# Spreading the loads and stores of a fused attention and mixture-of-experts kernel over its loop, and halving its first chunk

## The chip, the cores and the metric

The kernel runs on one core of one Trainium2 chip. The metric is the device time of one execution in microseconds (us), the median of the runs shown. Everything is fp32 except the small routing masks.

## What is computed

x has 16 batches of 256 rows of 128 numbers. One layer is computed on it: a layer norm without weights, and from its result xn both an attention with random features (no softmax over rows) and a feed-forward part in which each row goes to one of 8 experts.

```python
xn = _layernorm(x)
# attention: 16 heads of 8 numbers, 64 features for each head
q, k, v = xn @ Wq + bq, xn @ Wk + bk, xn @ Wv + bv        # split by heads
qp, kp = relu(q @ rw) + EPS, relu(k @ rw) + EPS           # 64 features a head
kv = einsum('bhsf,bhsd->bhfd', kp, v)
out = einsum('bhsf,bhfd->bhsd', qp, kv) / (qp . kp.sum(s) + EPS)
attn = out @ Wo + bo
# experts: the gate is a softmax over the best two, the row goes to the best one
e, gate = top1(xn @ wr + br)
ffn = (gelu(xn @ w1[e] + b1[e]) @ w2[e] + b2[e]) * gate
result = x + attn + ffn
```

## The kernel before

A row of x is a partition's line; a batch is K = 2 tiles of 128 rows, and a chunk is CB = 2 batches, so four tiles. There are 8 chunks (CHUNKS) and 16 batches (NBATCH). Each engine has its own program, and semaphores alone order them. There are four stages.

**Projections, chunk by chunk.** SyncE (SP) loads x. VectorE (DVE) makes the statistics of a row tile (`half_stats`, L945, `row_means`, L951). ScalarE (ACT) takes the root (`deviation`, L797), VectorE the reciprocal (`row_scale`, L957). VectorE and, from chunk 1 on, GpSimd (POOL) subtract and scale (`normalise`, L993 and L425). TensorE (PE) turns the four tiles (`turn_rows`, L505), ScalarE copies them out of PSUM (`save_xnT`, L802), TensorE multiplies by Wq and Wk over 512 columns (`project_qk`, L512 and L513) and by Wv (`project_v`, L523), and ScalarE or VectorE save the products. TensorE's order is fixed: q and k of chunk c, then the turn of chunk c + 1, then v of chunk c. Ahead of chunk 0 it turns a constant 20 times, and 4 times more after the turn of chunk 0 (`keep_warm`, L529).

**Attention, iterations 0 to 13.** Iteration i makes the key features of batch i (`k_features`, L582, which counts up `kf_ps`), the outputs of batch i - 3 (L645), a small turn (L627), the query features of batch i - 1 (L600), the projection by Wo of batch i - 4 (L657) and the key-value sums of batch i (`key_values`, L617). VectorE adds batch i - 4 to x (`residual`, L1115, which counts up `r_ready`). The routing is worked out beside it in iterations 1 to 6: `placed` reaches 2 in iteration 4 (`place_rows`) and 3 in iteration 6 (`name_experts`). From iteration 4 on GpSimd scatters the 32 row tiles with their gate into `sorted_x` in DRAM, sorted by expert (`move`, L459).

**Slots.** The sorted rows are 39 slots of 128 rows. SP loads the first 16 in three parts (`load_x_part`, L356) once all 32 moves have landed (`x_moved`). `turn_slot(0)` (L723) stands in iteration 13 ahead of `key_values(13)`. A slot is turned, multiplied by w1 (`up`, L735), by w2 (`down`, L749), and GpSimd adds the result into `out` (`put`, L486), which must hold batches' stored sums by then (`out_stored`, `x_stored`).

**Iterations 14 and 15 and the end.** Batches 10 to 15 were stored as bare x in the attention stage, and their sums are read back from `out` (`y_tok`), joined with attention and stored.

The order on SP's queue after the setup is written out by hand. It waits for `kf_ps` 5, loads all of w2 (2 MB) in one transfer and stores x of batches 10 to 15 (768 KB) in one. Then it waits for `placed` 3, stores sums 0 to 2, loads w1 for slots 0 to 5 (256 KB each, after reading the expert's number from SBUF), stores sums 3 to 8 as they come, waits for the moves and loads the three parts.

Of the kernel before, what the change touches and what calls it, by code (L numbers as in the profile page):

```python
# [9 lines left out]
ALU = mybir.AluOpType  # L10
ACT = mybir.ActivationFunctionType
# [35 lines left out]
QF_MOVES = {i: 2 for i in range(FIRST_MOVES, SPLIT - 1)}  # L47
W2_AT = 5
SLOT_RING = AHEAD
Y_RING = 16  # L50
# [11 lines left out]
STORED = 10  # L62
EARLY_STORES = 3
YT_LOADS = [(10, 12), (12, 16)]
# [6 lines left out]
def build(nc, x, Wq, bq, Wk, bk, Wv, bv, Wo, bo, rw, w1, b1, w2, b2, wr, br, out):  # L71
    ctx = ExitStack()
    with ctx:
# [108 lines left out]
        o_ps_t = ctx.enter_context(nc.psum_tensor("o_bank", [P, 512], F32))  # L182
        xnT_bank = [kv_ps_t[:, :], feat[2][:, 0:512]]
        q_bank = [feat[n][:, 0:CN] for n in range(2)]
        k_bank = [feat[n][:, CN:2 * CN] for n in range(2)]
# [64 lines left out]
        def due(eng, s, n):  # L250

            if n > 0:
                eng.wait_ge(s, n)
# [49 lines left out]
        def _(sp):  # L303
# [33 lines left out]
            for n in range(PADS):  # L337
                sp.dma_start(sorted_x.rearrange("(j c p) w -> p j c w", c=PADS, p=P)[:, :, n, :],
                             strided(ones_f[:, n, 0:1], [(0, FILLS), (1, XW)])).then_inc(filled, 16)
            sp.wait_ge(kf_ps, W2_AT)  # L340
            sp.dma_start(w2_sb[:, :].rearrange("p (e a d) -> p e a d", e=E, a=IB),
                         w2.rearrange("e (a p) d -> p e a d", p=P)).then_inc(w2_in, 16)
            sp.dma_start(out_b[STORED:NBATCH].rearrange("b p n -> p b n"), x_all[:, STORED:NBATCH, :]).then_inc(x_stored, 16)

# [37 lines left out]
            sp.wait_ge(x_moved, 16 * TILES)  # L382
# [19 lines left out]
        def _(pool):  # L402
# [19 lines left out]
            def normalise(c):  # L422
                pool.wait_ge(rstd_ready, c + 1)
# [7 lines left out]
            pool.wait_ge(xn_dve, 1)  # L431
            ones_of_v(ONES[1], ONES[2])
            normalise(1)
            pool.wait_ge(xn_dve, 2)
            ones_of_v(ONES[2], ONES[3]).then_inc(mask_ready, 1)
# [25 lines left out]

            pool.wait_ge(xn_dve, CHUNKS)
            moved = [0]
# [25 lines left out]

            pool.wait_ge(x_stored, 16)  # L490
            pool.wait_ge(out_stored, 16 * STORED)
# [7 lines left out]
        def _(pe):  # L499
            def turn_rows(c):  # L500
                due(pe, xn_ready, c)
                pe.wait_ge(xn_dve, c + 1)
                due(pe, xnT_ready, c - 1)
                for n in range(CT):
                    ins = pe.transpose(xnT_bank[c % 2][:, n * P:(n + 1) * P], rows_all[:, c * CT + n, 0:D], ident[:, :])  # L505
                ins.then_inc(xnT_ps, 1)

            def project_qk(c):
                s = c % 2
                pe.wait_ge(xnT_ready, c + 1)  # L510
# [16 lines left out]
            def keep_warm(n):  # L527
                for t in range(n):
                    pe.transpose(xnT_bank[1][:, (t % CT) * P:(t % CT + 1) * P], ident[:, :], ident[:, :])  # L529

            pe.wait_ge(consts_ready, 1)
            keep_warm(20)
            turn_rows(0)
            keep_warm(4)
            pe.wait_ge(wqk_in, 16 * 2)
            for c in range(CHUNKS):
                if c < EARLY:
                    project_qk(c)
                if c + 1 < CHUNKS:
                    turn_rows(c + 1)  # L540
                if EARLY <= c < LATE:
                    project_qk(c)
                if c < LATE:
                    project_v(c)

            def project_late_q():
                pe.wait_ge(xnT_ready, CHUNKS)
                v_in(pe, CB * CHUNKS)
                pe.matmul(late_bank, wq_sb[:, :], xnT[LATE % 2][:, :], start=True, stop=True).then_inc(qk_ps, 1)
# [205 lines left out]
            pe.wait_ge(placed, 3)  # L755
            pe.wait_ge(w2_in, 16)
            up(0)
# [31 lines left out]
        def _(act):  # L789
            act.wait_ge(eps_ready, 1)  # L790
            act.activation(warm[:, :], ln_eps[:, :], ACT.Sqrt)


            def deviation(c):
                act.wait_ge(mv_ready, c + 1)
                t = slice(c * CT, (c + 1) * CT)
                act.activation(std[:, t], meanvar[:, t, 1], ACT.Sqrt, bias=ln_eps[:, 0:1]).then_inc(std_ready, 1)  # L797

            def save_xnT(c):
                act.wait_ge(xnT_ps, c + 1)  # L800
                due(act, v_ps, 2 * c - 2)
                act.activation(xnT[c % 2][:, :], xnT_bank[c % 2], ACT.Copy).then_inc(xnT_ready, 1)  # L802
# [11 lines left out]

            deviation(0)
            save_xnT(0)
            deviation(1)
# [117 lines left out]
        def _(dve):  # L935
# [18 lines left out]
            def row_scale(c):  # L954
                dve.wait_ge(std_ready, c + 1)
                t = slice(c * CT, (c + 1) * CT)
                dve.reciprocal(rstd[:, t], std[:, t]).then_inc(rstd_ready, 1)  # L957
# [32 lines left out]
            def normalise(c):  # L990
                dve.wait_ge(rstd_ready, c + 1)
                for t in range(c * CT + NORM[c], (c + 1) * CT):
                    ins = dve.tensor_scalar(rows_all[:, t, 0:D], x_all[:, t // K, (t % K) * D:(t % K + 1) * D],  # L993
                                            meanvar[:, t, 0:1], rstd[:, t:t + 1], ALU.subtract, ALU.mult)
                ins.then_inc(xn_dve, 1)
# [108 lines left out]
            def residual(b):  # L1104
                dve.wait_ge(wo_ps, b + 1)
                bank = projected_bank(b)
                if b == STORED:
                    dve.wait_ge(x_stored, 16)
                    dve.tensor_copy(x_all[:, b, :], bank).then_inc(r_ready, 1)
                    return  # L1110
# [159 lines left out]
```

## Time and profile before

| | before |
|---|---|
| median of 3 runs | 198.28 us (198.19 to 199.67) |
| profiled execution, its own time | 198.22 us |
| profiled execution, span first to last instruction | 196.5 us |
| TensorE busy | 188.9 us, 96% |
| VectorE, ScalarE, GpSimd busy | 133.8, 133.9, 112.1 us |
| mean granted TensorE clock | 0.997 of full speed |
| DMA | 28.95 MB, mean 147 GB/s |

The profiled execution took 1.72 us more than its span, and it is 0.06 us from the median. Sums below are made against its 198.22 us. TensorE's matmuls overlap, so their starts are surer than their ends, which are modelled. A releaser named in a row is inferred from semaphores.

### The profile page before, as it was taken

The page shows a single profiled execution, that of the slowest core. Times are in us where ns is not written, and L with a number is a line of the kernel's source. Part 1 is how long each engine was busy: PE and PEld are TensorE (multiplying, and loading weights), DVE is VectorE, ACT ScalarE, POOL GpSimd, SP SyncE. Part 2 cuts the span into 40 slices and gives each one's busy share as a digit, 9 for nine tenths or more (in the row PEclk, how much of TensorE's full clock was granted, in tenths as well). Part 3 has the DMA queues.
Part 4 walks back from the last instruction along what each step waited for, and adds up shares of the span by engine and source line. Part 5 has one row for each costly group of instructions (what it writes and reads, how often), then busy time and mean ns, then how long its engine had stood idle before and what let it go on. Part 6 is the DMA issues. An engine that isn't in the chain of part 4 may idle for free.

```text
span 196.5 us, 7064 instructions
## 1 busy us (share of the span) xinstructions
PE 188.9 (96%) x2337; PEld 151.2 (77%) x2337; DVE 133.8 (68%) x482; ACT 133.9 (68%) x323; POOL 112.1 (57%) x124
## 2 busy tenths in 40 slices
PE   6799999999999999999999999999999999999992
PEld 6466767565666666666679999999999999976671
DVE  5889996678988777777754555545555455567882
ACT  3298879698788777777757565655656566547861
POOL 4659740000277777777003888888878888883100
PEclk9999999999999999999999999999999999999998
DMA  4831399910797683222396998999899993241503
GB/s 127 233 117 18 91 229 179 152 23 0 204 306 248 159 288 113 84 84 84 89 252 165 144 200 172 224 207 223 196 195 232 209 192 67 17 41 34 160 27 107
DMA packets 32146, 28.95 MB, mean 147 GB/s; under 512 B 4944, under 2 KB 25456, under 8 KB 32112
## 3 DMA queue, kind: packets, MB, share of 16 engines
q1 hardware_dynamic: 25472, 24.27, 46.4%
q0 software_dynamic: 6640, 4.24, 16.4%
q8 instruction: 20, 0.33, 0.7%
q14 instruction: 14, 0.11, 0.3%
HBM read 18.71 MB, written 10.23 MB: 147 GB/s over the span
## 4 chain that ended last, share of the span: by engine, by line
PE 85%; ACT 7%; DVE 4%; issue 2%; DMA 1%; DVEq 0%; ACTq 0%
PE feat L735 18%; PE o_bank L749 9%; PE feat L749 9%; PE feat L600 8%; PE feat L582 7%; PE o_bank L645 7%; PE kv_bank L617 7%; PE o_bank L657 3%; PE feat L512 3%; PE feat L513 3%; PE kv_bank L627 2%; PE o_bank L523 1%; PE feat L523 1%; PE feat L723 1%; ACT k_feat L849 1%
## 5 line engine op out<-in xcount | busy, mean ns | idle before, releaser
L486 POOL DMA_INDIRECT out<-k_all,slots_all x39 | 60.8, 1560 | 24.4 <-DVE k_all L1214 14.9
L907 ACT ACTIVATE q_all<-feat,b_T 128x128 f32<-128x128 f32 x156 | 44.5, 369 | 28.9 <-PE feat L735 28.9
L459 POOL DMA_INDIRECT sorted_x<-rows_all,place_i x32 | 31.3, 979 | 35.1 <-issue 35.1
L735 PE MATMUL feat<-v_all,w_slot 128*128 128x128 f32 x312 | 41.3, 275 | 0.4 <-issue 0.4
L735 PEld LDWEIGHTS feat<-v_all,w_slot 128*128 128x128 f32 x312 | 38.0, 192 | 0.8 <-issue 0.8
L749 PE MATMUL o_bank<-w_sb,q_all 128*128 x160 | 21.2, 275 | 0.0
L1206 DVE SCALAR_TENSOR_TENSOR gated_b<-b_all,slots_all,out_row 128x128 f32<-128x128 f32 x39 | 13.8, 354 | 10.8 <-issue 10.8
L847 ACT ACTIVATE k_feat<-feat 128x512 f32<-128x512 f32 x16 | 9.5, 596 | 16.0 <-PE feat L582 15.9
L749 PE MATMUL feat<-w_sb,q_all 128*128 x152 | 20.1, 275 | 0.0
L749 PEld LDWEIGHTS o_bank<-w_sb,q_all 128*128 128x128 f32 x160 | 19.4, 192 | 0.0
L582 PE MATMUL feat<-rw_bd,k_all 32*128 32x256 f32 x256 | 18.3, 400 | 0.2 <-ACT q_feat L860 0.2
L749 PEld LDWEIGHTS feat<-w_sb,q_all 128*128 128x128 f32 x152 | 18.5, 192 | 0.0
L600 PE MATMUL feat<-q_all,rw_bd 32*128 32x256 f32 x256 | 18.3, 400 | 0.0
L617 PE MATMUL kv_bank<-k_feat,v_all 128*32 128x129 f32 x512 | 17.7, 274 | 0.3 <-ACT ka L876 0.3
L860 ACT ACTIVATE q_feat<-feat 128x1024 f32<-128x1024 f32 x16 | 16.3, 1019 | 0.0
L849 ACT ACTIVATE k_feat<-feat 128x1024 f32<-128x1024 f32 x16 | 16.3, 1018 | 0.0
L645 PE MATMUL o_bank<-q_feat,ka 128*32 128x256 f32 x240 | 16.1, 385 | 0.1
L1087 DVE TENSOR_SCALAR k_feat<-feat 128x512 f32<-128x512 f32 x16 | 11.1, 691 | 7.0 <-PE feat L582 7.0
L617 PEld LDWEIGHTS kv_bank<-k_feat,v_all 128*32 128x32 f32 x512 | 14.0, 109 | 2.2 <-issue 1.0
L1125 DVE STREAM_TRANSPOSE pk_tok<-pk 128x512 f32<-128x512 f32 x14 | 9.9, 710 | 7.2 <-ACT pk L870 7.0
L582 PEld LDWEIGHTS feat<-rw_bd,k_all 32*128 32x128 f32 x256 | 11.6, 184 | 3.6 <-issue 2.9
L600 PEld LDWEIGHTS feat<-q_all,rw_bd 32*128 32x128 f32 x256 | 11.6, 184 | 3.1 <-issue 2.8
(165 smaller groups left out, 306.3 us busy)
## 6 DMA issues: line engine op xcount, KB each, us to landing
w_slot<-in_w SPq DMA_DIRECT2D x39, 256.0 KB
sorted_x<-ones_f SPq DMA_DIRECT2D x4, 650.0 KB, 12.5
out<-x_all SPq DMA_DIRECT2D x16, 128.0 KB
x_all<-in_x SPq DMA_DIRECT2D x7, 256.0 KB, 3.8
slots_all<-sorted_x SPq DMA_DIRECT2D x23, 65.0 KB, 3.6
out<-x_all SPq DMA_DIRECT2D x1, 768.0 KB, 13.0
out<-k_all,slots_all POOLq DMA_INDIRECT x39, 5.0
slots_all<-sorted_x SPq DMA_DIRECT2D x1, 520.0 KB, 5.3
```

The lines of the kernel that those rows point to most:

```text
L459: pool.indirect_dma_start(sorted_x, bass.IndirectOffsetOnAxis(ap=place_i[:, t:t + 1], axis=0), rows_all[:, t, :], None).then_inc(x_moved, 16)
L486: pool.indirect_dma_start(out_rows, bass.IndirectOffsetOnAxis(ap=slot_rows[j % SLOT_RING][:, D + 1:XW].bitcast(I32), axis=0), y_sb[j % Y_R ...
L582: ins = pe.matmul(banks[g // 2][:, at:at + GH * F], k_all[r, b * S + k * P:b * S + (k + 1) * P], rw_bd[r, :], start=True, stop=True)
L600: ins = pe.matmul(banks[g // 2][:, at:at + S], rw_bd[r, half * P:(half + 1) * P], q_all[r, b * S:(b + 1) * S], start=True, stop=True)
L617: ins = pe.matmul(kv_bank[GD * j:GD * (j + 1), par, :], v_all[:, K * b + k, GD * c:GD * (c + 1)], k_feat[s][:, j * 2 * K + k * 2 + par, :] ...
L645: ins = pe.matmul(bank[GD * j:GD * (j + 1), par * S:(par + 1) * S], ka[(b + 1) % 2][:, par * P + GD * j:par * P + GD * (j + 1)], q_feat[s] ...
L735: ins = pe.matmul(bank[:, a * P:(a + 1) * P], w1_slot[j % W1_RING][:, a * P:(a + 1) * P], xsT[j % X_RING][:, :], start=True, stop=True)
L749: ins = pe.matmul(bank, hidden_T[u][:, a * P:(a + 1) * P], w2_sb[:, bass.ds(e * IB * D + a * D, D)], start=(a == 0), stop=(a == IB - 1))
L849: act.activation(k_feat[s][:, 2 * GH:4 * GH, 0:P], second[:, :].rearrange("p (c n) -> p c n", n=P), ACT.Relu) \
L860: act.activation(q_feat[b % 2][:, NC // 2:NC, :].rearrange("p c n -> p (c n)"), query_pair(b)[1][:, :], ACT.Relu) \
L907: act.activation(hidden_T[j % H_RING][:, a * P:(a + 1) * P], hid_bank[j % HID][:, a * P:(a + 1) * P], ACT.Gelu, bias=b1_T[:, bass.ds(e * I ...
L1206: dve.scalar_tensor_tensor(out=gated_b2[j % 2][:, :], in0=b2_all[:, bass.ds(e * D, D)], scalar=slot_rows[j % SLOT_RING][:, D:D + 1], in1=o ...
```

## The change

Two edits that share no engine's code.

**Chunk 0 in two halves.** Statistics, roots, reciprocals, normalised rows, turns, copies and the projections q and k of chunk 0 are made for batch 0 and then for batch 1. Every later wait on the counters of this stage moves up by one, as chunk 0 counts twice. `keep_warm(4)` becomes `keep_warm(2)`.

**SP's queue.** w2 goes out as 8 transfers of 256 KB, one for each expert, x of batches 10 to 15 as 6 stores of 128 KB, and w1 for slots 0 to 5 and the stores of sums 0 to 8 take their place in the same loop. The loop has 9 rounds, n = 5 to 13, and each begins when `kf_ps` reaches n. The loads of w1 start in round 8, after `placed` 3. Waits on `w2_in` and `x_stored` count the pieces.

```diff
+W1_AT = 8
-EARLY_STORES = 3
+        first_xnT_bank = [kv_ps_t[:, 0:S], feat[2][:, 512:512 + S]]
@@ SP
-            sp.wait_ge(kf_ps, W2_AT)
-            sp.dma_start(w2_sb[:, :].rearrange("p (e a d) -> p e a d", e=E, a=IB),
-                         w2.rearrange("e (a p) d -> p e a d", p=P)).then_inc(w2_in, 16)
-            sp.dma_start(out_b[STORED:NBATCH].rearrange("b p n -> p b n"), x_all[:, STORED:NBATCH, :]).then_inc(x_stored, 16)
...
-            sp.wait_ge(placed, 3)
-            for b in range(EARLY_STORES):
-                store_summed(b)
-            for j in range(W1_RING):
-                load_w1(j)
-            for b in range(EARLY_STORES, STORED - 1):
-                store_summed(b)
+            def load_w2(e):
+                sp.dma_start(w2_sb[:, e * IB * D:(e + 1) * IB * D].rearrange("p (a d) -> p a d", a=IB),
+                             w2[e].rearrange("(a p) d -> p a d", p=P)).then_inc(w2_in, 16)
+
+            for n in range(W2_AT, SPLIT):
+                sp.wait_ge(kf_ps, n)
+                if n < W2_AT + E:
+                    load_w2(n - W2_AT)
+                if n < W2_AT + NBATCH - STORED:
+                    b = STORED + n - W2_AT
+                    sp.dma_start(out_b[b], x_all[:, b, :]).then_inc(x_stored, 16)
+                if n == W1_AT:
+                    sp.wait_ge(placed, 3)
+                if n >= W1_AT:
+                    load_w1(n - W1_AT)
+                store_summed(n - W2_AT)
             sp.wait_ge(x_moved, 16 * TILES)
@@ TensorE
+            def turn_first_rows(h):
+                pe.wait_ge(xn_dve, h + 1)
+                for n in range(K):
+                    ins = pe.transpose(first_xnT_bank[h][:, n * P:(n + 1) * P], rows_all[:, K * h + n, 0:D], ident[:, :])
+                ins.then_inc(xnT_ps, 1)
+
+            def project_first(w, bank, h):
+                pe.wait_ge(xnT_ready, h + 1)
+                return pe.matmul(bank[:, h * S:(h + 1) * S], w[:, :], xnT[0][:, h * S:(h + 1) * S], start=True, stop=True)
...
             keep_warm(20)
-            turn_rows(0)
-            keep_warm(4)
+            turn_first_rows(0)
+            keep_warm(2)
             pe.wait_ge(wqk_in, 16 * 2)
+            turn_first_rows(1)
+            project_first(wq_sb, q_bank[0], 0)
+            project_first(wk_sb, k_bank[0], 0)
+            project_first(wq_sb, q_bank[0], 1).then_inc(qk_ps, 1)
+            project_first(wk_sb, k_bank[0], 1).then_inc(qk_ps, 1)
             for c in range(CHUNKS):
-                if c < EARLY:
+                if 0 < c < EARLY:
                     project_qk(c)
@@ ScalarE
-            deviation(0)
-            save_xnT(0)
+            for h in range(CB):
+                first_deviation(h)
+            for h in range(CB):
+                save_first_xnT(h)
             deviation(1)
@@ VectorE
+            def first_means(h):
+                half_stats(0, h)
+                dve.wait_ge(stats_ready, h + 1)
+                for t in range(h * K, (h + 1) * K):
+                    ins = dve.bn_aggr(meanvar[:, t, :], stats[:, t, :])
+                ins.then_inc(mv_ready, 1)
+
+            def first_normalise(h):
+                dve.wait_ge(std_ready, h + 1)
+                ts = slice(h * K, (h + 1) * K)
+                dve.reciprocal(rstd[:, ts], std[:, ts]).then_inc(rstd_ready, 1)
+                dve.wait_ge(rstd_ready, h + 1)
+                for t in range(h * K, (h + 1) * K):
+                    ins = dve.tensor_scalar(rows_all[:, t, 0:D], x_all[:, 0, t * D:(t + 1) * D] if h == 0 else
...
-            for c in range(CHUNKS):
+            for h in range(CB):
+                first_means(h)
+            for h in range(CB):
+                first_normalise(h)
+            for c in range(1, CHUNKS):
```

## Rows read from the trace of the kernel before

**Rows 1.** The page: busy time, granted clock and DMA share in 40 slices, one DMA queue.
```profile
PE 188.9 (96%) x2337; PEld 151.2 (77%) x2337; DVE 133.8 (68%) x482; ACT 133.9 (68%) x323; POOL 112.1 (57%) x124
...
PEclk9999999999999999999999999999999999999998
DMA  4831399910797683222396998999899993241503
...
q8 instruction: 20, 0.33, 0.7%
```

**Rows 2.** Timeline, first 10 us: start, us, engine, line, operation, tiles, count, idle before.
```profile
3.11 0.87 DVE L945 BATCH_NORM_STATS2 stats<-x_all 128x6 f32<-128x128 f32 x4 [0.24 <-DMA x_all<-in_x]
...
4.43 0.30 ACT L797 ACTIVATE std<-meanvar,ln_eps 128x4 f32<-128x4 f32 x1 [2.15 <-DVE meanvar L951]
...
4.76 0.18 DVE L957 RECIPROCAL rstd<-std 128x4 f32<-128x4 f32 x1 [0.36 <-ACT std L797]
4.98 1.12 DVE L993 TENSOR_SCALAR rows_all<-x_all,meanvar,rstd 128x128 f32<-128x128 f32 x4
...
6.84 0.60 ACT L802 ACTIVATE slots_all<-kv_bank 128x512 f32<-128x512 f32 x1 [2.11 <-PE kv_bank L505]
...
7.58 1.10 PE L512 MATMUL feat<-slots_all,wq_sb 128*128 128x512 f32 x2 [0.34 <-ACT slots_all L802]
...
7.94 0.87 POOL L425 TENSOR_SCALAR rows_all<-x_all,meanvar,rstd 128x128 f32<-128x128 f32 x1 [0.21 <-DVE rstd L957]
...
9.01 0.14 PEld L505 LDWEIGHTS feat<-ident,rows_all 128*128 128x128 f32 x1 [0.31 <-POOL rows_all L425]
9.37 0.60 PE L505 MATMUL feat<-ident,rows_all 128*128 128x128 f32 x4
```

**Rows 3.** The same timeline, later: GpSimd's tiles and TensorE's turn of chunk 3.
```profile
13.40 1.64 POOL L425 TENSOR_SCALAR rows_all<-x_all,meanvar,rstd 128x128 f32<-128x128 f32 x2 [1.44 <-DVE rstd L957]
...
15.59 0.60 PE L505 MATMUL feat<-ident,rows_all 128*128 128x128 f32 x4
```

**Rows 4.** Chain that ended last, 53 to 68 us: start, us, engine, tile, line, count.
```profile
53.04 1.15 PE feat L582 x16
...
56.63 0.90 PE o_bank L657 x16
...
58.44 1.07 PE feat L582 x16
...
61.97 0.64 PE o_bank L657 x16
62.62 1.15 PE kv_bank L617 x32
...
67.93 0.88 PE kv_bank L617 x32
```

**Rows 5.** Timeline of SP: the issue of w2, and of the three parts of slots.
```profile
48.93 0.84 SPq L341 DMA_DIRECT2D w_sb<-in_w  x1
...
94.85 2.47 SPq L356 DMA_DIRECT2D slots_all<-sorted_x  x3
```

**Rows 6.** DMA issues, size, median us to landing: bare x, part 0, w2 (size misread).
```profile
out<-x_all SPq DMA_DIRECT2D x1, 768.0 KB, 13.0
...
slots_all<-sorted_x SPq DMA_DIRECT2D x1, 130.0 KB, 3.0
...
w_sb<-in_w SPq DMA_DIRECT2D x1, 0.5 KB, 11.0
```

**Rows 7.** Timeline: TensorE's turn of slot 0.
```profile
98.34 0.33 PE L723 MATMUL feat<-ident,slots_all 128*128 128x128 f32 x1
```

**Rows 8.** Timeline of GpSimd: the first, the eleventh and the last of 32 moves.
```profile
52.76 1.22 POOL L459 DMA_INDIRECT sorted_x<-rows_all,place_i  x1 [25.62 <-issue]
...
65.68 1.15 POOL L459 DMA_INDIRECT sorted_x<-rows_all,place_i  x1 [0.30 <-issue]
...
92.56 0.96 POOL L459 DMA_INDIRECT sorted_x<-rows_all,place_i  x1 [0.30 <-issue]
```

More of the change, by code:

```diff
@@ L422, in normalise @@
             def normalise(c):
-                pool.wait_ge(rstd_ready, c + 1)
+                pool.wait_ge(rstd_ready, CB + c)
                 for t in range(c * CT, c * CT + NORM[c]):
@@ L430, in _ @@
             ones_of_v(ONES[0], ONES[1])
-            pool.wait_ge(xn_dve, 1)
+            pool.wait_ge(xn_dve, CB)
             ones_of_v(ONES[1], ONES[2])
             normalise(1)
-            pool.wait_ge(xn_dve, 2)
+            pool.wait_ge(xn_dve, CB + 1)
             ones_of_v(ONES[2], ONES[3]).then_inc(mask_ready, 1)
@@ L460, in move @@
                                         rows_all[:, t, :], None).then_inc(x_moved, 16)
-            pool.wait_ge(xn_dve, CHUNKS)
+            pool.wait_ge(xn_dve, CB + CHUNKS - 1)
             moved = [0]
@@ L488, in put @@
                                         compute_op=ALU.add).then_inc(y_out[j % Y_RING], 16)
-            pool.wait_ge(x_stored, 16)
+            pool.wait_ge(x_stored, 16 * (NBATCH - STORED))
             pool.wait_ge(out_stored, 16 * STORED)
@@ L501, in turn_rows @@
                 due(pe, xn_ready, c)
-                pe.wait_ge(xn_dve, c + 1)
-                due(pe, xnT_ready, c - 1)
+                pe.wait_ge(xn_dve, CB + c)
+                if c > 1:
+                    pe.wait_ge(xnT_ready, CB + c - 2)
                 for n in range(CT):
@@ L506, in turn_rows @@
                 ins.then_inc(xnT_ps, 1)
+            def turn_first_rows(h):
[6 more added lines that the diff above has]
+                return pe.matmul(bank[:, h * S:(h + 1) * S], w[:, :], xnT[0][:, h * S:(h + 1) * S], start=True, stop=True)
             def project_qk(c):
                 s = c % 2
-                pe.wait_ge(xnT_ready, c + 1)
+                pe.wait_ge(xnT_ready, CB + c)
                 due(pe, qk_saved, 2 * c - 2)
@@ L546, in project_late_q @@
             def project_late_q():
-                pe.wait_ge(xnT_ready, CHUNKS)
+                pe.wait_ge(xnT_ready, CB + CHUNKS - 1)
                 v_in(pe, CB * CHUNKS)
@@ L755, in _ @@
             pe.wait_ge(placed, 3)
-            pe.wait_ge(w2_in, 16)
+            pe.wait_ge(w2_in, 16 * E)
             up(0)
@@ L791, in _, with first_deviation, save_first_xnT @@
             act.activation(warm[:, :], ln_eps[:, :], ACT.Sqrt)
+            def first_deviation(h):
+                act.wait_ge(mv_ready, h + 1)
+                t = slice(h * K, (h + 1) * K)
+                act.activation(std[:, t], meanvar[:, t, 1], ACT.Sqrt, bias=ln_eps[:, 0:1]).then_inc(std_ready, 1)
+            def save_first_xnT(h):
+                act.wait_ge(xnT_ps, h + 1)
+                act.activation(xnT[0][:, h * S:(h + 1) * S], first_xnT_bank[h], ACT.Copy).then_inc(xnT_ready, 1)
             def deviation(c):
-                act.wait_ge(mv_ready, c + 1)
+                act.wait_ge(mv_ready, CB + c)
                 t = slice(c * CT, (c + 1) * CT)
@@ L799, in save_xnT @@
             def save_xnT(c):
-                act.wait_ge(xnT_ps, c + 1)
+                act.wait_ge(xnT_ps, CB + c)
                 due(act, v_ps, 2 * c - 2)
@@ L954, in row_scale @@
             def row_scale(c):
-                dve.wait_ge(std_ready, c + 1)
+                dve.wait_ge(std_ready, CB + c)
                 t = slice(c * CT, (c + 1) * CT)
@@ L990, in normalise @@
             def normalise(c):
-                dve.wait_ge(rstd_ready, c + 1)
+                dve.wait_ge(rstd_ready, CB + c)
                 for t in range(c * CT + NORM[c], (c + 1) * CT):
                     ins = dve.tensor_scalar(rows_all[:, t, 0:D], x_all[:, t // K, (t % K) * D:(t % K + 1) * D],
+                                            meanvar[:, t, 0:1], rstd[:, t:t + 1], ALU.subtract, ALU.mult)
+                ins.then_inc(xn_dve, 1)
+            def first_means(h):
[11 more added lines that the diff above has]
+                    ins = dve.tensor_scalar(rows_all[:, t, 0:D], x_all[:, 0, t * D:(t + 1) * D] if h == 0 else
+                                            x_all[:, 1, (t - K) * D:(t - K + 1) * D],
                                             meanvar[:, t, 0:1], rstd[:, t:t + 1], ALU.subtract, ALU.mult)
@@ L1107, in residual @@
                 if b == STORED:
-                    dve.wait_ge(x_stored, 16)
+                    dve.wait_ge(x_stored, 16 * (NBATCH - STORED))
                     dve.tensor_copy(x_all[:, b, :], bank).then_inc(r_ready, 1)
```

## The prediction

> **What bounds the kernel now.** I read the page first. TensorE is busy for 188.9 of 196.5 us and its clock is granted at 9 tenths or more in every slice but the last, which reads 8 [rows 1]. So TensorE is the bound nearly everywhere, and the change adds and removes no column of its work. What it can win is only time in which TensorE stood or was slowed: the start, up to about 9 us, and small excesses later. I then read the timeline of the first 10 us and the chain of waits through the attention loop for such excesses, and last the three other queues (SP, GpSimd, DMA) for what could become late.
>
> In the start the chain runs through everybody. VectorE's statistics start at 3.11, the root follows at 4.43, VectorE idles 0.36 for it, the four normalised tiles end at 4.98 + 1.12 = 6.10, ScalarE copies the turned rows from 6.84 to 7.44, and q starts at 7.58 [rows 2]. The turn of chunk 1 starts its matmuls at 9.37, while its first weight load was released by GpSimd's tile already at 9.01 [rows 2]. There TensorE was late by 9.37 - 9.01 = 0.36, and behind that point the projections run back to back.
>
> In the loop the chain of waits is all TensorE. From iteration 5 to 6 its key features are 58.44 - 53.04 = 5.40 apart. The next iteration ends at 62.62 + 1.15 = 63.77, 5.33 long. The one after ends at 67.93 + 0.88 = 68.81, 5.04 long [rows 4]. The excess lies inside blocks of matmuls that wait for nothing: the 16 of L657 take 0.90 in iteration 5 and 0.64 in iteration 6, and the 32 of L617 take 1.15 in iteration 6 and 0.88 in iteration 7 [rows 4]. Each pause is 0.26 to 0.27, together 0.53. Both lie where w2 and bare x are in flight: w2 is issued at 48.93 and lands 11.0 later, at 59.9, and bare x, issued behind it, needs 13.0 [rows 5, 6], so until about 63. A slice of the page is 4.9 long, and the eleventh to thirteenth, 49 to 64, read 7, 9 and 7 tenths of DMA [rows 1]. What TensorE could want from the DMA engines inside a block is its instructions: a queue of its own brought 20 pieces, 0.33 MB, so 16.5 KB each [rows 1].
>
> **Chunk 0 in halves.** VectorE still makes four tiles of statistics, means and normalised rows. New are one reciprocal (0.18), and a few more waits on its own semaphores. Gone is the idle 0.36, as the root of half 0 (0.30) runs under the statistics of half 1 [rows 2]. From 3.11 to 4.43 went into four tiles [rows 2], two of them end at about 3.8, and all of them at 4.5 with the added wait. Then 0.18 + 0.56 gives half 0 at 5.3, and as much again half 1 at 6.1 (bounds 6.0 and 6.2). So VectorE reaches chunk 1 when it did before, or up to 0.1 later. TensorE gets half 0 early, but half 1 at 6.1. Its turns end at 6.5 and ScalarE copies half a bank, not shown here, between 0.30 (half of the 0.60) and 0.60, which is hidden under q and k of half 0. Both projections of both halves, which took from 7.58 to about 9.54 (1.96), then run from 6.5 to 8.5. They end 1.0 earlier, but nearly all of that is not usable: the next thing on TensorE is the turn of chunk 1, which waits for GpSimd's tile, 7.94 + 0.87 = 8.81, released at 9.01 [rows 2], and this has not moved. The stall goes there, some 0.5 of idle from 8.5 to 9.0. The gain is 0.36 less VectorE's 0 to 0.1: I take 0.30. Bounds are 0 (if the wait of chunk 1 grows by as much) and 0.36.
>
> Does it survive? VectorE waited for ScalarE's roots, which now come earlier too, so chunk 2 moves along. GpSimd's two tiles of chunk 3 end at 13.40 + 1.64 = 15.04, with TensorE's turn at 15.59 [rows 3], 0.55 of room against 0.3. Loads of x are ahead. The later stretches are chained to TensorE and ScalarE, so the 0.30 reaches the end.
>
> **SP's loop.** w2, 1 issue, becomes 8, and bare x 6 instead of 1. A round has at most four issues; at the 0.84 of w2's [rows 5] each that is 3.4 of the 5.04 of an iteration. Behind a waiting SP stand only its own later transfers. Round n waits for `kf_ps` n and at its end for the residual of batch n - 5, which VectorE makes late in iteration n - 1, so before `kf_ps` n + 1: no round holds up the next. The last piece of w2 goes in round 12, at about 85, w1 for slot 5 in round 13, at about 90, and no slot is multiplied before slot 0 is turned at 98.34 [rows 7]. The cover is 8 or more; a landing takes 3.0 for 130 KB and even the whole w2 took 11.0 [rows 6]. If that cover were gone, `up(0)` would stand for the remainder. All of the extra waits on counts cost nothing, as the pieces landed long before. The sum of batch 8 is stored by the same wait as before, so the parts are issued when the moves have landed, as before.
>
> What this edit gives is the two pauses, if they come from the burst: 0 to 0.53. But another limit is near. GpSimd's 32 moves run back to back from 52.76 to 92.56 + 0.96 = 93.52 [rows 8], the parts are issued at 94.85 once they have landed, part 0 needs 3.0 [rows 5, 6] and is there at 97.85 to 97.9, and TensorE turns slot 0 at 98.34 [rows 7]. Room: 0.44. If TensorE gains 0.53 over GpSimd, 0.09 of it stalls at that turn. I take 0.44. Two moves took 1.22 and 1.15 where the usual is 0.96 [rows 8]; less burst could shorten them by 0.2 to 0.4 in all and lift that limit.
>
> Sum: 198.22 - 0.30 - 0.44 = 197.48, say 197.5.
>
> **Rivals.**
> - *The pauses stay* (0.27). They may belong to the instruction stream itself, and come at a block boundary whatever else is in flight. For it: they start in blocks 62.62 - 56.63 = 6.0 apart, a rhythm of its own, and the DMA slices of the slots stage are as full, mostly 8 or 9 tenths, without TensorE falling behind its 96% [rows 1, 4]. Against it: two pauses in the two iterations under the burst, and none in iteration 7's block. Then only the start counts: 198.22 - 0.30 = 197.92. The Trainium skill, Runtime: NRT & Kernel Launch, section Instruction fetch mechanics, has instructions refilled in 16 KiB blocks over a DMA queue of the sequencer's own and calls the fetch hidden, which speaks for this rival; by it the sum would be 197.92.
> - *The start gives nothing* (0.12). VectorE comes 0.3 late to chunk 1 through the added waits, or a later wait swallows the gain. Then 198.22 - 0.44 = 197.78, or 198.22 if the pauses stay too.
> - *Slower: the moves come late* (0.12). Transfers from SP now run beside the moves in all nine rounds, where they did in the first third. A move that met one took 1.15 in place of 0.96 [rows 8]. With a hit of 0.19 in each round, nine in place of about two, the last move ends 1.3 later; w1 for slot 5 also travels while the last moves land. It decides beyond 0.44 of lateness: 1.3 - 0.44 = 0.9 of stall at slot 0, and 198.22 - 0.30 + 0.9 = 198.8. Against it: moves beside the w2 burst mostly kept 0.96, and GpSimd has its own queue.
> - Something else, either way (0.07).
>
> **Numbers.** The forecast has 0.42. Between 197.0 (both gains full, moves shorter) and 198.6 lie the forecast, the first two rivals and the mild half of the third, about 8 in 10 with the rest left for surprises. One per cent, about what a measurement of this kernel can tell, is 1.98 us: below 196.3 or above 200.3. No sum reaches either, so within 1% has 0.93, faster 0.04 (a gain of a kind I don't see), slower 0.03 (moves late by over 2.4).
>
> **What would show it.** The matmuls of chunk 1's turn start at 9.0 to 9.1, not 9.37, with TensorE idle before them. q of chunk 0 starts near 6.5. The chain through iterations 5 to 7 has pitches of 5.05 and L657 and L617 blocks of 0.64 and 0.88 throughout. The 32 moves take 40.8 or less, and TensorE reaches slot 0 about when part 0 lands. It is wrong if pitches of 5.3 remain or move elsewhere, if the moves stretch, or if chunk 1's normalised rows come later than 8.9.

## The result, and the profile after

| | before | after |
|---|---|---|
| median | 198.66 us (198.19 to 199.67, 8 runs) | 197.72 us (197.25 to 198.25, 8 runs) |
| ratio | 1 | 0.9939, 95% interval 0.9912 to 0.9966 |
| profiled execution, its own time and span | 198.22, 196.5 us | 198.25, 196.5 us |

The change is 0.6% faster: 0.94 us by the medians, 1.2 by the ratio (0.7 to 1.7). The two profiled executions are equally long, so they can't be compared as wholes. The one of before is among its fastest, the one of after is the slowest of its eight. What they show is where time was won and where it was lost again.

The page of the kernel after (busy times, DMA share in 40 slices), against [rows 1]:

```profile
PE 188.9 (96%) x2339; PEld 151.8 (77%) x2339; DVE 134.2 (68%) x483; ACT 134.7 (69%) x325; POOL 111.6 (57%) x124
...
DMA  4831399800355677565485998999999993241503
```

TensorE has the same work. The DMA slices between 49 and 64 us, 7, 9 and 7 tenths before, read 3, 5 and 5, and those from 74 to 98 us rose, from 3, 2, 2, 2 and 3 to 7, 5, 6, 5 and 4.

The timeline of the first 9 us after, against [rows 2]:

```profile
2.97 0.49 DVE L978 BATCH_NORM_STATS2 stats<-x_all 128x6 f32<-128x128 f32 x2
...
5.71 0.86 DVE L978 BATCH_NORM_STATS2 stats<-x_all 128x6 f32<-128x128 f32 x4
...
6.18 0.61 PE L523 MATMUL feat<-slots_all,wq_sb 128*128 128x256 f32 x2
...
7.63 0.87 POOL L431 TENSOR_SCALAR rows_all<-x_all,meanvar,rstd 128x128 f32<-128x128 f32 x1 [0.20 <-DVE rstd L990]
...
8.71 0.42 PEld L512 LDWEIGHTS feat<-ident,rows_all 128*128 128x128 f32 x4 [1.02 <-POOL rows_all L431]
8.74 0.63 PE L512 MATMUL feat<-ident,rows_all 128*128 128x128 f32 x4 [0.65 <-DVE rows_all L1026]
```

q of chunk 0 starts at 6.18 instead of 7.58. VectorE begins the statistics of chunk 1 at 5.71, GpSimd's tile starts at 7.63 instead of 7.94, and the turn of chunk 1 starts at 8.74 instead of 9.37: 0.63 won, with TensorE idle before it.

The chain of the kernel after, from 67 us on, where iteration 9 is:

```profile
67.67 1.07 PE feat L604 x16
...
72.77 1.07 PE feat L604 x16
...
75.21 0.62 PE feat L622 x2
75.83 0.46 issue
76.30 1.14 PE feat L622 x14
...
78.89 1.08 PE feat L604 x16
```

In iterations 5 to 7, where before lost its 0.53 [rows 4], the pitch is now 5.05. But iteration 9 has 78.89 - 72.77 = 6.12: after 2 of 16 matmuls of L622 TensorE stood for about a microsecond without waiting for any semaphore. Iteration 10 has 5.27, so 0.22 more. In this execution that gives back the start's 0.63 and the loop's 0.53.

The starts of the same five blocks show where each profile lost time, so I set them side by side for the kernels below. They are starts of first matmuls in the timelines: the turn of chunk 1, the key features of batches 0, 5 and 13, and slot 0's turn. "end" is the start of the last instruction. "Twice", which is far longer, is left out.

```
kernel              turn 1    k 0    k 5   k 13  slot 0     end   k5 to k13  k13 to slot 0
before                9.37  29.42  53.04  94.16   98.34  196.44       41.12           4.18
after                 8.74  28.81  52.43  94.20   98.38  196.47       41.77           4.18
halves only           9.44  29.51  53.13  94.51   98.68  196.78       41.38           4.17
loop only             9.31  29.35  52.98  93.92   98.09  196.18       40.94           4.17
early                 8.71  28.78  52.42  93.04   97.21  195.30       40.62           4.17
extra loads           8.85  28.92  52.55  93.21   98.74  196.87       40.66           5.53
early, whole          9.24  29.28  53.46  94.14   98.32  196.42       40.68           4.18
14 pieces at 5        9.15  29.22  52.85  93.52   97.69  195.78       40.67           4.17
early, 12 turns      10.03  30.36  53.98  94.64   98.81  196.90       40.66           4.17
single at 5           9.08  29.15  52.79  95.41   99.58  197.68       42.62           4.17
after, again          9.43  29.51  53.12  94.88   99.05  197.14       41.76           4.17
early, again          9.10  29.18  52.81  93.49   97.66  195.76       40.68           4.17
early, 16 and 6       8.80  28.87  52.49  93.11   97.28  195.37       40.62           4.17
```

From slot 0 to the end each takes 98.09 to 98.13. From k 0 to k 5 each takes 23.61 to 23.64, but for "early, whole" (24.18, a pause of 0.56 in iteration 2), and from turn 1 to k 0 each takes 20.04 to 20.08, but for "early, 12 turns" (20.33). All else that the kernels differ by lies in three places: the start up to the turn of chunk 1, iterations 5 to 12, and the turn of slot 0. Eight pitches without a pause are 8 x 5.05 = 40.4.

### The profile page after: what moved, and what is told of

It is laid out like the page before. It is cut to its first block, busy times and chain, and to the rows that moved or that the text cites. A ratio compares the mean times of both kernels' runs of the same rounds, so it can differ in the third digit from the quotient of the medians.

```text
span 196.5 us, 7081 instructions
## 1 busy us (share of the span) xinstructions
PE 188.9 (96%) x2339; PEld 151.8 (77%) x2339; DVE 134.2 (68%) x483; ACT 134.7 (69%) x325; POOL 111.6 (57%) x124
## 4 chain that ended last, share of the span: by engine, by line
PE 84%; ACT 7%; DVE 5%; issue 2%; DMA 1%; DVEq 0%; ACTq 0%
PE feat L757 18%; PE o_bank L771 9%; PE feat L771 9%; PE feat L622 8%; PE feat L604 7%; PE o_bank L667 7%; PE kv_bank L639 7%; PE o_bank L679 3%; PE feat L529 3%; PE feat L530 3%; PE kv_bank L649 2%; PE o_bank L540 1%; PE feat L540 1%; PE feat L745 1%; ACT k_feat L882 1%
## 5 line engine op out<-in xcount | busy, mean ns | idle before, releaser
L622 PE MATMUL feat<-q_all,rw_bd 32*128 32x256 f32 x256 | 19.0, 400 | 0.5 <-issue 0.5
L622 PEld LDWEIGHTS feat<-q_all,rw_bd 32*128 32x128 f32 x256 | 11.9, 184 | 4.0 <-issue 3.7
```

What stands on the lines that cost most here:

```text
L622: ins = pe.matmul(banks[g // 2][:, at:at + S], rw_bd[r, half * P:(half + 1) * P], q_all[r, b * S:(b + 1) * S], start=True, stop=True)
```

## The experiments

Theory A held that TensorE's pauses in the loop come from its instruction pieces waiting behind SP's transfers, theory B that they belong to the instruction stream whatever else is in flight. For the start the question was whether its 0.6 arrives at the end.

The experiments were timed in three sets, each with the kernel before in it. Set one has halves only, loop only, early and twice, and its median of the kernel before is 198.35. Set two has extra loads, early whole, 14 pieces at 5 and early with 12 turns (198.74). Set three has single at 5, early with 16 and 6, and the two repeats (199.18). Medians of different sets can't be compared closely. Each ratio is to the kernel before of its own set.

### Each part alone

Halves only: SP's queue of before in the kernel after.

```diff
-            for n in range(W2_AT, SPLIT):
-                sp.wait_ge(kf_ps, n)
...
+            sp.wait_ge(kf_ps, W2_AT)
+            sp.dma_start(w2_sb[:, :].rearrange("p (e a d) -> p e a d", e=E, a=IB),
+                         w2.rearrange("e (a p) d -> p e a d", p=P)).then_inc(w2_in, 16)
+            sp.dma_start(out_b[STORED:NBATCH].rearrange("b p n -> p b n"), x_all[:, STORED:NBATCH, :]).then_inc(x_stored, 16)
```

> Only chunk 0 in halves; SP's queue as in the kernel before. Both theories: the turn of chunk 1 starts its matmuls at about 8.74 in place of 9.37, and nothing of that is lost by the end, so 0.6 us below the kernel before (198.66 to about 198.05). Theory A (TensorE's pauses in the attention loop come from its instruction pieces waiting behind other transfers) expects about the pauses of before, near the burst of w2 and bare x; theory B (the pauses belong to the instruction stream, whatever else is in flight) the same number. If it is 0.3 or less below, the later stages swallow a part of the start's gain.

Measured: 198.38 us (197.74 to 199.4, 12 runs), ratio 1.0001 (0.9979 to 1.0024). No gain is shown; the interval runs from 0.5 us slower to 0.4 faster. The chain of its profile, first the start, then iteration 5:

```profile
1.60 4.53 PE feat L543 x20
6.13 0.43 PE kv_bank L515 x2
...
9.44 0.63 PE feat L509 x4
```

```profile
56.72 0.59 PE o_bank L676 x10
57.31 0.44 issue
57.75 0.42 PE o_bank L676 x6
```

Two things ate the gain in this execution. The 20 turns of the constant took until 6.1, though half 0 was ready at 5.0, and the turn of chunk 1 started at 9.44. Between the two stands ScalarE: it copies half 1 at 7.45 (6.38 in the kernel after) and makes the root of chunk 1 only then, at 7.73, while VectorE idles 1.11 for it. And iteration 5 has one pause of 0.83 (its pitch is 5.88), where before had 0.53 in two.

Loop only: the loop of after in the kernel before.

```diff
+            for n in range(W2_AT, SPLIT):
+                sp.wait_ge(kf_ps, n)
+                if n < W2_AT + E:
+                    load_w2(n - W2_AT)
...
+                store_summed(n - W2_AT)
```

> Only SP's loop; chunk 0 as in the kernel before. Theory A: spreading 2.75 MB over nine rounds shortens or lengthens the pauses; by the medians so far, 0.94 less 0.6 for the start, it is 0.3 us below the kernel before. Theory B: no change, 0 within 0.2 us. The profile shows pitches of iterations 5 to 13: 5.05 without a pause, more with one.

Measured: 197.96 us (197.7 to 198.38, 12 runs), ratio 0.9976 (0.9957 to 0.9995), 0.5 us faster with 0.1 to 0.9 as bounds. Its iterations 5 to 12 take 40.94 against 41.12. Iteration 9 has a pause here too, of 0.25:

```profile
73.32 1.07 PE feat L587 x16
...
75.76 1.39 PE feat L605 x16
...
78.61 1.07 PE feat L587 x16
```

By the middles of the ratios the parts don't add up: 0.0 and 0.5 alone, 1.2 together (0.7 to 1.7). But the bounds are wide, 0.4 for the halves and 0.9 for the loop at best, so the times don't exclude that they do.

### The transfers moved, multiplied, joined

Early: w2 and bare x in pieces, but all when `kf_ps` is 2, where the DMA slices of before read 1 and 0 a little later [rows 1]. In its profile the first piece goes out at 32.19 and the last store at about 47, so the burst begins in a slice that reads 9 and only its second half falls into the quiet ones.

```diff
+            sp.wait_ge(kf_ps, 2)
+            for e in range(E):
+                load_w2(e)
+            for b in range(STORED, NBATCH):
+                sp.dma_start(out_b[b], x_all[:, b, :]).then_inc(x_stored, 16)
             for n in range(W2_AT, SPLIT):
                 sp.wait_ge(kf_ps, n)
-                if n < W2_AT + E:
-                    load_w2(n - W2_AT)
-                if n < W2_AT + NBATCH - STORED:
-                    b = STORED + n - W2_AT
-                    sp.dma_start(out_b[b], x_all[:, b, :]).then_inc(x_stored, 16)
```

> The changed kernel, with the 8 pieces of w2 and the 6 stores of bare x all issued when kf_ps is 2, at about 38 us, where the DMA engines are nearly idle; w1 and the stores of sums stay in the loop. Theory A: fewer and shorter pauses in iterations 5 to 13, their sum below 0.4 us, and 0.3 to 0.6 us below the changed kernel (197.1 to 197.4). Theory B: pauses as in the changed kernel and the same time within 0.2 us.

Measured: 197.36 us (197.11 to 198.91, 12 runs), ratio 0.9964 (0.9947 to 0.9982). By the ratios it isn't better than the kernel after. The loop is down to 40.62. All that is left is 0.22 in iteration 10, which all kernels with w1 in the rounds have (0.16 in "early, 12 turns"), and before and halves only don't (0.03). Its cause is open. The chain:

```profile
77.74 1.08 PE feat L604 x16
...
81.26 0.73 PE o_bank L679 x14
81.99 1.01 PE kv_bank L639 x32
83.01 1.06 PE feat L604 x13
```

Twice: each piece of w2 loaded a second time in its round, SP waiting for the first to land.

```diff
                 store_summed(n - W2_AT)
+                if n < W2_AT + E:
+                    sp.wait_ge(w2_in, 16 * (2 * (n - W2_AT) + 1))
+                    load_w2(n - W2_AT)
```

> The changed kernel, with each 256 KB piece of w2 loaded a second time at the end of its round, so 2 MB more in the loop. Theory A: more or longer pauses, 0.4 us or more above the changed kernel. Theory B: the same time within 0.2 us. A third way: the last moves of GpSimd land later and TensorE stands at the turn of slot 0, which the profile would show there.

Measured: 210.39 us (209.55 to 211.78, 5 runs), ratio 1.06. It is the third way. Who waited for whom on TensorE, then SP's timeline, then busy time and granted clock in stretches:

```profile
PE feat L749 <- DMA slots_all<-sorted_x: 10.5, 1, 10.5
```

```profile
95.92 4.60 SPq L373 DMA_DIRECT2D w_sb<-in_w  x2
...
104.70 1.60 SPq L353 DMA_DIRECT2D slots_all<-sorted_x  x3
```

```profile
100.00:108.00 8.00, 0.15 (x1) 0.15 (x1) 0.00 (x0) 0.00 (x0) 0.00 (x0) 0.50 0.72 207
108.00:117.00 9.00, 8.71 (x62) 7.62 (x63) 1.42 (x7) 2.57 (x9) 0.00 (x0) 0.50 0.49 146
117.00:120.00 3.00, 3.00 (x29) 3.00 (x29) 1.64 (x5) 2.10 (x8) 0.39 (x1) 1.00 0.41 112
```

SP's rounds outgrew the iterations, and the parts of the slots are at the end of SP's queue: issued at 104.70 instead of 94.68. TensorE stood 10.5 at slot 0. While it stood its clock fell to half (1.2 GHz of 2.4), and it worked at that level until 117. Yet the loop itself (40.67) had no pause but the 0.22, in spite of 2 MB more. That speaks against theory A in its plain form.

Extra loads: 256 KB more in each round, into a tile that nothing reads. SP waits for such a load only a round later (1.4 and 0.9 us in its profile).

```diff
+                due(sp, extra_in, 16 * (n - W2_AT))
+                sp.dma_start(extra[:, :], w1[(n - W2_AT) % E]).then_inc(extra_in, 16)
...
+            sp.wait_ge(extra_in, 16 * (SPLIT - W2_AT))
             sp.wait_ge(x_moved, 16 * TILES)
```

> The changed kernel with one more load of 256 KB in each of SP's nine rounds, into a tile that nothing reads; SP never waits for it before the next round, so this adds traffic without SP's waits that spoiled the doubled w2. Theory A (TensorE's pauses come from transfers in flight): pauses of iterations 5 to 13 sum to more than the changed kernel's, and the median is 0.4 us or more above it (198.1 or more). Theory B (pauses belong to the stream): within 0.2 us of the changed kernel.

Measured: 198.15 us (197.12 to 201.16, 12 runs), ratio 0.9971 (0.9939 to 1.0002). The median came where theory A had it, but not by its reason (the ratio's interval overlaps that of the kernel after). The loop has 40.66, again only the 0.22. The loss is at slot 0. TensorE's timeline, and what SP waited for:

```profile
98.74 0.33 PE L750 MATMUL feat<-ident,slots_all 128*128 128x128 f32 x1 [1.29 <-DMA slots_all<-sorted_x]
```

```profile
SPq L393 <- DMA sorted_x<-rows_all,place_i: 1.5, 1, 1.5
```

GpSimd issued its last move at 91.68 and the moves had landed only by 95.2; in the early kernel they were issued as late (91.56) and the parts left at 93.85, in the kernel after 91.86 and 94.68. Part 0 itself then took 3.5 us, against 2.2 in the early kernel and 3.1 in the kernel after. This is the rival of the late moves, with its place (1.36 at slot 0), but it is the landing that stretched, of the moves and of part 0, and not the issue.

14 pieces at 5: the early kernel with its burst where before has it.

```diff
-            sp.wait_ge(kf_ps, 2)
+            sp.wait_ge(kf_ps, 5)
```

> The early kernel with its 14 pieces issued together at kf_ps 5 in place of 2: halves, pieces, but one burst beside iterations 4 to 6 as in the kernel before. If a burst there makes the pauses, one or two pauses of 0.3 to 0.9 us return in iterations 5 and 6 and the median is 0.3 to 0.8 us above the early kernel. If only the number of pieces matters, it is at the early kernel's time.

Measured: 197.65 us (197.23 to 197.92, 12 runs), ratio 0.9945 (0.992 to 0.9969). No pause in iterations 5 and 6. Of the two outcomes in the expectation this is the second: here the same bytes at the same time did no harm in pieces. The chain:

```profile
56.44 0.65 PE o_bank L679 x16
57.09 0.90 PE kv_bank L639 x32
```

Single at 5: the same kernel, with w2 as one transfer and bare x as one store.

```diff
-            for e in range(E):
-                load_w2(e)
-            for b in range(STORED, NBATCH):
-                sp.dma_start(out_b[b], x_all[:, b, :]).then_inc(x_stored, 16)
+            sp.dma_start(w2_sb[:, :].rearrange("p (e a d) -> p e a d", e=E, a=IB),
+                         w2.rearrange("e (a p) d -> p e a d", p=P)).then_inc(w2_in, 16)
+            sp.dma_start(out_b[STORED:NBATCH].rearrange("b p n -> p b n"), x_all[:, STORED:NBATCH, :]).then_inc(x_stored, 16)
```

> The kernel with the burst at kf_ps 5, but w2 as one transfer of 2 MB and bare x as one store of 768 KB, as in the kernel before; halves, w1 and stores of sums stay in the rounds. Two profiles with such single transfers had pauses of 0.56 and 0.84 us in iterations 5 and 6, and the profile with the same bytes in 14 pieces had none. If the single transfers make the pauses, they return there (0.5 to 0.9 us) and the median is 0.3 to 0.6 above the 197.65 of the pieces. If the pauses come by chance of the execution, profile and median may look like the pieces'.

Measured: 199.05 us (198.06 to 200.85, 12 runs), ratio 0.9992 (0.9951 to 1.0032). Its pause is the largest of all, in the very block in which halves only has its own and before its first:

```profile
56.38 0.59 PE o_bank L678 x10
56.97 1.54 issue
58.52 0.42 PE o_bank L678 x6
```

Iteration 5 has 6.98. Between the two kernels the only difference in the program is 2 transfers or 14, with the waits that count them. The DMA engines are as busy in both profiles from 52 to 60 us (a share of 0.97 to 1.13 as the profile counts it), but SP is done with issuing at 54.9 for the two transfers and at 58.4 for the 14, so size and pace change together. By the profiles the difference is worth 1.95 up to k 13 (42.62 to 40.67); by the ratios, from two sets, about 0.5%, with intervals that just overlap.

### What the pauses go with

The trace keeps each packet of the queue that brings TensorE's instructions, 16384 bytes each. I list where the piece that follows the one at 43 us begins, and the piece in iteration 9, each counted from the start of that iteration's key features (5 and 9), beside the pause in that iteration (pitch less 5.05).

```
kernel            piece from k 5, pause in 5        piece from k 9, pause in 9
single at 5             +3.1          1.93                -0.3          0
halves only             +2.0          0.83                -2.7          0.11
before                  +1.5          0.29                -2.8          0.12
early, 12 turns          0.0          0                    0.0          0
early, whole            -0.4          0                   -0.3          0
after, again            -0.5          0                   +1.0          1.07
early, again            -0.6          0                   -0.4          0
14 pieces at 5          -0.7          0                   -0.6          0
extra loads             -1.3          0                   -1.3          0
after                   -1.5          0                   +1.4          1.07
loop only               -1.5          0                   +0.4          0.25
twice                   -1.6          0                   -3.5          0
early                   -1.9          0                   -0.3          0
early, 16 and 6         -1.9          0                   -0.6          0
```

The pieces that begin late are those with a pause behind them. In iteration 5 it is nearly one for one: 0.5 us later from before to halves only costs 0.54 more, 1.1 later to single at 5 costs 1.10 more. The other pause of before, 0.27 in iteration 6, stands behind its next piece, 2.2 after k 6, and the 0.56 of "early, whole" in iteration 2 behind a piece 2.4 after k 2 (-0.2 to +1.2 in the other kernels with the same burst). The 0.11 and 0.12 in iteration 9 and the 0.22 of iteration 10 don't go with late pieces.

The place of the pauses says the same. Counted in all of TensorE's instructions in the trace, they lie at the 705th (early, whole), the 1218th (before, halves only, single at 5), the 1474th (before, its second) and the 1986th (after, twice over; loop only from the 1983rd on). These are 513, 256 and 512 apart, and 20 pieces for some 5190 instructions are about 259 each. So each lies where a new piece of instructions begins, and there TensorE goes on 2.2 to 2.6 us after the piece began to arrive (3.2 in early, whole). Where the 1218th comes without a pause, its piece had begun 3.8 to 5.7 before.

So TensorE waited for its instructions in these pauses. What makes a piece late is less sure. The three profiles with single transfers at k 5 have it 1.5 to 5 us later than all those with pieces, but "early, whole" shows that a burst in pieces can have a late one too, and in iteration 9 a piece was late in some of the kernels with a transfer or two in each round. No run delayed such a piece by itself, and each kernel has only one or two profiles.

### The start

Early, whole: the early kernel with chunk 0 as before (`turn_rows(0)`, `project_qk(0)`, `keep_warm(4)`).

> The kernel before with w2 and bare x issued in pieces at kf_ps 2 and w1 in the loop, but chunk 0 whole: the early kernel without the halves. If the halves are worth 0.6 us wherever the pauses don't hide it, this is 0.6 above the early kernel's 197.36, so near 198.0, and its turn of chunk 1 starts at 9.3 to 9.4. If the halves are worth nothing, as the run of the halves alone seemed to say, it is at 197.4.

Measured: 198.13 us (197.77 to 198.43, 12 runs), ratio 0.9971 (0.9949 to 0.9994). The medians are 0.6 to 0.8 above the early kernel's, but those are from other sets, and by the ratios the difference is 0.1 (to 0.9964) or 1.0 (to 0.9922). In its own set stands "14 pieces at 5", with halves: 0.5 lower in the median and in the fastest run (197.23 to 197.77), with overlapping intervals. So about 0.5 for the halves is supported, not shown. The profiles agree in the turn of chunk 1 (9.24 to 8.71), and this one lost a further 0.56 to a pause in iteration 2.

Early, 12 turns: `keep_warm(20)` becomes `keep_warm(12)`.

> The early kernel with 12 turns of the constant ahead of chunk 0 in place of 20. In the profile of the halves alone TensorE turned the constant at 0.21 us each until 5.9 and so was late for the first half, which was ready at 5.1. If this queue of turns is what loses the halves' gain in such executions, the spread of the times becomes narrower and the median 0.1 to 0.2 us lower. If TensorE's idle between 4.2 and 5.1 lets its clock rise later, the projections run at the lower level of the clock (0.21 us per quarter bank would be 0.43), and the median is 0.3 or more higher.

Measured: 198.74 us (197.35 to 200.09, 12 runs), ratio 1.0006 (0.9979 to 1.0032), 1.1 above "14 pieces at 5" in the same set. The second outcome. The chain:

```profile
5.28 0.69 PE kv_bank L518 x2
...
6.82 3.41 PE feat L523 x8
10.23 0.68 PE feat L512 x4
```

The eight matmuls of the four quarter projections took 3.41; in the kernel after they start at 6.18 and the turn of chunk 1 follows from 8.74, with idle time between. At 0.43 for each they took twice the 0.21 of the kernel after, which is the lower level, 1.2 GHz. The trace's clock records have full speed begin at 10.6 here, after TensorE had idled from 4.4 to 5.28; in the kernels with 20 turns it begins between 4.3 and 7.4, though TensorE's turns start at the same times in all of them up to 4.2.

Early, 16 and 6: `keep_warm(16)` ahead of half 0, `keep_warm(6)` behind it.

> The early kernel with 16 turns of the constant ahead of half 0 and 6 behind it, in place of 20 and 2. With TensorE's clock at its lower level the 16 end at about 5.0, when half 0 is ready (5.1), so an execution whose clock rises late no longer loses the 0.8 us for which the 20 run on. If that queue is what costs, late executions gain 0.3 to 0.6 and the median is 0.1 to 0.3 below the early kernel's in the same call. If fewer turns ahead make the clock rise later, as with 12, it is above it.

Measured: 197.93 us (197.19 to 201.13, 12 runs), ratio 0.9945 (0.9913 to 0.9978), against 197.53 for the early kernel in the same set. Its profile had an early clock (4.9), so it says nothing of the late ones. No gain is shown.

### Once more

> The changed kernel once more, for a second profile and a median beside the others. If the pause of 1.07 us in iteration 9 of its first profile belongs to the order of its transfers, it is there again; if it is chance, the sum of pauses in iterations 5 to 13 is 0.3 to 0.6 and the span 195.3 to 195.7.

> The early kernel once more, beside the changed one on the same chip. If w2 and bare x in the quiet stretch save anything over one piece a round, it is 0.2 to 0.4 us below the changed kernel, with the pause of 0.22 us in iteration 10 as its only one. If the difference of the two medians so far (197.36 and 197.72, from different calls) was chance, they agree within 0.15 us.

Measured: after 197.38 us (197.09 to 198.92, 9 runs), ratio 0.9919 (0.9886 to 0.9953); early 197.53 us (197.15 to 198.2, 11 runs), ratio 0.9922 (0.989 to 0.9954). They agree. So w2 and bare x in the quiet stretch save nothing that the times show. The profile of after again has the pause in the same block, at the same matmul:

```profile
75.89 0.62 PE feat L622 x2
76.51 0.46 issue
76.97 1.14 PE feat L622 x14
```

So it isn't chance alone. But both its profiles are the slowest executions of their sets. A run of 197.1 has no room for it, so most timed executions have it smaller or not at all. What makes the difference between executions is open. None of the versions beats the kernel after by more than the measurement tells.

## Why the prediction came out as it did

The forecast was 197.5 us, range 197.0 to 198.6, within 1% at 0.93. Measured were 197.72 and, in another set, 197.38. Time and range held. Two of its terms were not what they were said to be: the start gave more, and the loop gave some of its own back. That the two errors go against each other is luck.

- **What bounds it:** held. TensorE's work is the same, and nearly all differences are idle time in three places.
- **The start, 0.30:** mis-sized. The step that failed is "VectorE reaches chunk 1 when it did before, or up to 0.1 later". It got there 0.30 earlier (5.71 for 6.01), as its idle 0.36 went and the added waits cost little. With it GpSimd's tile came earlier and the turn of chunk 1 by 0.63. The stall did go to that wait, as said. What I had not priced: the 20 turns of the constant stand ahead of half 0, with 0.8 of room before half 0 existed and none now. In the kernels with halves and 20 turns, with the clock at full from 4.3 to 5.2 us the turn of chunk 1 is at 8.7 to 8.8, from 6.0 at 8.9, from 6.4 to 6.6 at 9.1, from 7.3 to 7.4 at 9.4. What a late clock costs with chunk 0 whole isn't shown: the three such profiles all had it at full by 4.6. So it is open whether the rival "the start gives nothing" is right for such executions.
- **It survives to the end:** held in the profiles up to k 5, 23.61 to 23.64 from k 0 in all kernels but one. By the times of the halves alone no gain is shown.
- **The burst's pauses, 0.53:** they went, and theirs was the right place. The step that failed is that they go for good, with pitches of 5.05 throughout: the loop of after has a pause of 1.07 in iteration 9 and 0.22 in 10, in both profiles, and its iterations 5 to 12 took 0.65 longer than before's. "Move elsewhere" was the prediction's own sign of being wrong. By the times the loop alone gave 0.5 (0.1 to 0.9), about the 0.44 forecast.
- **Room of 0.44 at slot 0:** not tested by the change (4.18 from k 13 to slot 0, as before). The early kernel gained 1.1 by k 13 and lost nothing there. The limit moved along with it: GpSimd's last move was issued at 91.56 for 92.56, 0.62 because its first one was earlier too (52.14 for 52.76) and 0.38 because they took less time, which the prediction had as possible but not in its sum. Part 0 then took 2.2 in place of 3.0, which it had not priced. So the limit was put too near.
- **Rival, pauses stay:** as put, wrong, as they come and go with SP's transfers. But its rhythm is real: the two pauses of before stand at two neighbouring pieces of instructions, 256 instructions apart. Bytes in flight alone don't make them either (twice, extra loads); the traces point to how the transfers are cut and placed. The Trainium skill, Runtime: NRT & Kernel Launch, section Instruction fetch mechanics, has pieces of 16 KiB; the packets of 16384 bytes agree. It calls the fetch mostly hidden; here it went with pauses of up to 1.93, so the measurement decides.
- **Rival, late moves:** not in the change, but real: with 256 KB more a round TensorE lost 1.36 at slot 0.
- **SP's rounds keep up:** held; in the profile after SP still waited for `kf_ps`, 5.9 us in all for seven of the rounds. With each piece of w2 loaded twice and two waits on landings in each round it failed, and cost 12 us.

What the parts do together is not settled. In the two profiles with halves and single transfers the pauses are 0.83 and 1.93, where before had 0.53, which would hide the halves' gain. Whether the halves make them longer, or it is the chance of one profile each, no run shows.

## What to carry to other kernels

A large transfer that nobody is waiting for can still cost time, if an engine's instructions come over the same DMA engines: 2 MB and 768 KB as two transfers or as 14 pieces from the same moment differed by about 0.5% in time, with intervals that just overlap, and by 1.95 us in their profiles. Pieces are no safeguard: a burst of them went with a pause of 0.56 in "early, whole". To find such a wait, look for a pause inside a block, behind no semaphore, and compare its place with the packets of the instruction queue. The Trainium skill, DMA: Bandwidth & Descriptors, section Bandwidth, asks for transfers of 1 MiB or more; that is for their rate, and here, where the rate didn't matter, the profiles went the other way.

When a dependent step is brought forward, look at what stands ahead of it on its engine's queue, filler included: its room was part of the old schedule. And when a profile pair shows no difference, compare starts of blocks before believing it: here a pause of 1.07 and a spread of 0.7 at the start, which differ between executions, were enough to hide it.

## What the runs showed of the hardware

- TensorE's full clock began anywhere between 4.3 and 7.4 us in kernels whose turns start at the same times up to 4.2 (128 columns each, 0.21 apart from 1.6 us on, 0.11 once the clock was full). With idle time from 4.4 to 5.28 it began at 10.6 in the one profile of that kernel. While TensorE stood for 10.5 us it fell to half, and it came back at 117, after 9 us of work.
- A pause of TensorE can lie inside a block, behind no semaphore, and come at the same matmul in two executions (after, L622, two of 16 done). The pauses of 0.25 and more stood about 256 of its instructions or a multiple of that apart, and TensorE went on 2.2 to 3.2 us after a packet of 16384 bytes on the instruction queue had begun.
- From GpSimd's last scattered write to the landing of all took at most 2.3 us in the early kernel (93.85 less 91.56), at most 2.8 in the kernel after (94.68 less 91.86) and 3.5 (95.20 less 91.68) with one more load a round, at the same pace of issue.
